# Experts over three groups of tokens, the maxima of three batches among them, and value products in two halves

### What does this kernel compute?

```python
x = x + L0_xattn(layernorm(x), ctx, ctx)      # one head, causal
x = x + L0_ffn(layernorm(x))                  # experts: gelu(x W1[e] + b1[e]) W2[e] + b2[e], gated by the top 2
x = x + L1_xattn(layernorm(x), ctx, ctx)      # 16 heads: softmax(q k^T / sqrt(8)) v, then Wo
x = x + L1_ffn(layernorm(x))                  # relu(x Wq1^T + b1) Wq2^T + b2, weights rounded to -1, 0, 1
```

### Which lines change?

- The experts run over three groups of 512, 256 and 256 tokens; each later use of a half (`queries`, statistics, `add`) goes by group.
- 20 units of maxima, six in group 1 and fourteen in group 2, run between chunks, one to every second chunk; the other 12 run beside slots 1 to 4 and 13 to 20. The six empty slots are gone.
- `values` issues its two key tiles in different slots; the steps after it come a slot later, `outputs` too.
- After the last pair, batches are visited in reverse order within a slot.
- GpSimd fills `v_ext` ahead of the parts of the keys, and VectorE computes the values of the second attention earlier.

```diff
-    GAP = 6
-    SLOTS = range(N + GAP + 12)
+    SLOTS = range(N + 12)
+    GROUPS = ((0, HT), (HT, QT), (HT + QT, QT))
...
-    DURING = {(3, 0): 0, (3, 1): 1, (3, 2): 2, (3, 3): 3, (4, 0): 4, (4, 1): 5, (4, 2): 6, (4, 3): 7, (5, 0): 8, (5, 2): 9, (5, 3): 10,
-              (6, 0): 11, (6, 1): 12, (6, 2): 13, (6, 3): 14, (7, 0): 15}
+    DURING = {(1, 5, 1): 0, (1, 5, 3): 1, (1, 6, 1): 2, (1, 6, 3): 3, (1, 7, 1): 4, (1, 7, 3): 5,
+              (2, 0, 1): 6, (2, 0, 3): 7, (2, 2, 1): 8, (2, 2, 3): 9, (2, 3, 1): 10, (2, 3, 3): 11, (2, 4, 1): 12, (2, 4, 3): 13,
+              (2, 5, 1): 14, (2, 5, 3): 15, (2, 6, 1): 16, (2, 6, 3): 17, (2, 7, 1): 18, (2, 7, 3): 19}
+    INSIDE = len(DURING)
...
-    for n, units in ((15, (16, 17)), (16, (18, 19)), (17, (20, 21)), (18, (22, 23)), (19, (24,)), (20, (25,)), (21, (26,)), (22, (27,)),
-                     (23, (28,)), (24, (29,)), (25, (30,)), (26, (31,))):
-        BESIDE[n] = list(units)
+    for n, unit in zip((1, 2, 3, 4, 13, 14, 15, 16, 17, 18, 19, 20), range(INSIDE, N)):
+        BESIDE[n] = [unit]
...
-                mm(bank[:, c, :], hi, half_of(x2T_hi, h), start=True, stop=False)
...
+                o = bank[:, c, 0:GROUPS[q][1] * P]
+                mm(o, hi, group_of(x2T_hi, q), start=True, stop=False)
+                mm(o, hi, group_of(x2T_lo, q), start=False, stop=False)
+                mm(o, lo, group_of(x2T_hi, q), start=False, stop=True).then_inc(p_z, 1)
...
+            for q in range(1, NGR):
+                for e in range(E):
+                    for c in range(FC):
+                        if e < E - 1:
+                            inner(q, e + 1, c)
+                        elif q < NGR - 1:
+                            inner(q + 1, 0, c)
+                        outer(q, e, e % 2, c)
+                        besides(q, e, c)
...
+            for n in SLOTS:
+                for j in range(2):
+                    if n < N and 2 * n + j >= 3:
+                        scores_T(2 * n + j)
+                    if j == 0 and n % 2 == 1 and 3 <= n < N:
+                        values((n - 3) // 2, 1)
+                if n % 2 == 0 and 2 <= n <= N:
+                    values((n - 2) // 2, 0)
+                if n == N:
+                    values(N // 2 - 1, 1)
+                for u in BESIDE[n]:
+                    maxima(u)
...
+                for b in order(n):
+                    rest(b, n - NG * (b + 1))
...
+                if (q, e, c) == (1, 2, 1):
+                    queries(0, bank[:, 7, :])
+                    ternary(0)
+                if (q, e, c) == (1, 3, 0):
+                    ternary(1)
+                if (q, e, c) == (2, 0, 2):
+                    normalise(acc, xn, HT, 5, QT).then_inc(v_xn, 1)
```

More of the change, by code:

```diff
@@ L46, in build @@
     N = B * NG
-    GAP = 6
-    SLOTS = range(N + GAP + 12)
[L52 to L56, removed]
-    DURING = {(3, 0): 0, (3, 1): 1, (3, 2): 2, (3, 3): 3, (4, 0): 4, (4, 1): 5, (4, 2): 6, (4, 3): 7, (5, 0): 8, (5, 2): 9, (5, 3): 10,
-              (6, 0): 11, (6, 1): 12, (6, 2): 13, (6, 3): 14, (7, 0): 15}
-    BESIDE = {n: [] for n in SLOTS}
-    for n, units in ((15, (16, 17)), (16, (18, 19)), (17, (20, 21)), (18, (22, 23)), (19, (24,)), (20, (25,)), (21, (26,)), (22, (27,)),
-                     (23, (28,)), (24, (29,)), (25, (30,)), (26, (31,))):
-        BESIDE[n] = list(units)
-    PARTS_AT = {1: 1, 19: 2, 27: 3}
-    Q_T, Q_AT = 5, 6
+    SLOTS = range(N + 12)
+    GROUPS = ((0, HT), (HT, QT), (HT + QT, QT))
+    NGR = len(GROUPS)
+    GROUP_OF = (0, None, 1, 2)
+    DURING = {(1, 5, 1): 0, (1, 5, 3): 1, (1, 6, 1): 2, (1, 6, 3): 3, (1, 7, 1): 4, (1, 7, 3): 5,
+              (2, 0, 1): 6, (2, 0, 3): 7, (2, 2, 1): 8, (2, 2, 3): 9, (2, 3, 1): 10, (2, 3, 3): 11, (2, 4, 1): 12, (2, 4, 3): 13,
+              (2, 5, 1): 14, (2, 5, 3): 15, (2, 6, 1): 16, (2, 6, 3): 17, (2, 7, 1): 18, (2, 7, 3): 19}
+    INSIDE = len(DURING)
+    BESIDE = {n: [] for n in SLOTS}
+    for n, unit in zip((1, 2, 3, 4, 13, 14, 15, 16, 17, 18, 19, 20), range(INSIDE, N)):
+        BESIDE[n] = [unit]
+    PARTS_AT = {1: 1, 6: 2, 21: 3}
+    Q_T, Q_AT = 6, 7
     SCALE0 = float(D) ** -0.5
@@ L177, in ffn_bank, with order, group_of @@
             return i if b == B - 1 else 7
+        def order(n):
+            return range(B) if n < N else reversed(range(B))
+        def group_of(t, q):
+            first, n = GROUPS[q]
+            return t[:, first * P:(first + n) * P]
         def half_of(t, h):
@@ L186, in build @@
         d_kz = sem("d_kz")
-        d_qr = [sem(f"d_qr{h}") for h in range(2)]
+        d_qr = [sem(f"d_qr{q}") for q in range(NGR)]
         d_mr = [sem(f"d_mr{b}") for b in range(B)]
@@ L287, in _ @@
             load_maxima(0)
+            load_queries(1)
             load_maxima(1)
[L289 to L292, removed]
+            load_maxima(2)
+            load_queries(2)
+            load_maxima(3)
+            store(0)
+            store(1)
             store(B - 2)
@@ L337, in _ @@
             pool.wait_ge(v_gate, 1)
+            own(nc.gpsimd.memset(v_ext[:], 0.0))
+            nc.gpsimd.memset(v_ext[:, :, :, DK:DK + 1], 1.0).then_inc(c_vz, 1)
             pool.wait_ge(a_k1, 2)
@@ L373, in _ @@
             query_parts(1)
+            power(6)
+            query_parts(2)
             residual(1)
@@ L376, in _ @@
                 for b in range(B):
-                    step = n - END[b]
+                    step = n - NG * (b + 1)
                     if step == 5:
-                        power(6 + b)
+                        power(7 + b)
                         if b:
@@ L478, in _, with inner @@
                 ins.then_inc(p_v1, 1)
-            def inner(h, e, c, first=False):
-                n = (h * E + e) * FC + c
+            def inner(q, e, c, first=False):
+                n = (q * E + e) * FC + c
                 if not first:
                     pe.wait_ge(a_gelu, n - (FC - 1))
-                if h == 0 and c == 0:
+                if q == 0 and c == 0:
                     pe.wait_ge(v_w1lo, e + 1)
@@ L498, in outer, with step @@
                 w = w2_raw[:, bass.ds(e * FC + c, 1), :].rearrange("p a d -> p (a d)")
-                for t in range(HT):
+                last = GROUPS[q][1] - 1
+                for t in range(last + 1):
                     ins = mm(bank[:, 4 + par, t * P:(t + 1) * P], hid[:, par, c, t * P:(t + 1) * P], w,
-                             start=(c == 0 and t == 0), stop=(c == FC - 1 and t == HT - 1))
+                             start=(c == 0 and t == 0), stop=(c == FC - 1 and t == last))
                 if c == FC - 1:
                     ins.then_inc(p_o2, 1)
-            def step(h, e, par, first=False, beside=None):
+            def step(q, e, par, first=False, beside=None):
                 for c in range(FC):
-                    inner(h, e + 1, c)
-                    outer(h, e, par, c, first)
+                    inner(q, e + 1, c)
+                    outer(q, e, par, c, first)
                     if beside:
@@ L530, in ternary_T, with queries_T, queries @@
                 ins.then_inc(p_fwT, 1)
[L532 to L543, removed]
+            def queries_T(q, o):
+                pe.wait_ge(v_xn, 5 + q)
+                first, n = GROUPS[q]
+                for i in range(n):
+                    ins = tr(o[:, i * P:(i + 1) * P], xn[:, first + i, :], ident[:])
+                ins.then_inc(p_x3T, 1)
+            def queries(q, o):
+                pe.wait_ge(a_x3T, q + 1)
+                mm(o, wq[:], group_of(xnT, q), start=True, stop=True).then_inc(p_q1, 1)
             def score(w):
@@ L550, in score @@
                     pe.wait_ge(a_fwT, 2)
-                if w in (2 * N // 2, 2 * N // 2 + 1):
-                    pe.wait_ge(v_o2, 2 * E)
+                if w in (QT * INSIDE, QT * INSIDE + 1):
+                    pe.wait_ge(v_o2, NGR * E)
                 elif w >= 2:
                     pe.wait_ge(v_max, w - 1)
-                if w == QT * NG + QT + 1:
+                if w == QT * NG:
+                    pe.wait_ge(v_q1, 2)
                     pe.wait_ge(a_nm, 1)
-                if g == qt == 0 and b % 2 == 0:
-                    pe.wait_ge(d_qr[b // 2], 16 * TERMS)
+                if g == qt == 0 and b != 1:
+                    pe.wait_ge(d_qr[GROUP_OF[b]], 16 * TERMS)
                 ins = mm(bank[:, score_bank(w), :].rearrange("p (j k) -> p j k", j=2), q_st[0:KROWS, g, b * S + qt * P:b * S + (qt + 1) * P],
@@ L614, in _ @@
                 outer(0, E - 1, 1, c)
[L616 to L642, removed]
-                    for c in range(FC):
-                        outer(1, e, e % 2, c)
-                        beside(c)
@@ L646, in _, with besides @@
-            last7 = [(v_max, QT * N // 2)]
+            def besides(q, e, c):
+                if (q, e, c) == (1, 0, 0):
+                    pe.wait_ge(v_b2, 2)
+                    pe.wait_ge(a_absf, 2)
```

(193 more changed lines are left out.)

58 lines of the change are left out of this document (29 added, 29 removed).

### What does the profiler show before the change?

How to read it: one execution, slowest core, us unless ns; L and a number is a source line. 1 busy time by engine, 2 the same in 40 slices (tenths; PEclk the granted TensorE clock), 3 DMA queues, 4 the chain that set the end, 5 groups by cost and what they waited for, 6 DMA issues and landing times.

```text
span 247.5 us, 4039 instructions
## 1 busy us (share of the span) xinstructions
PE 212.0 (86%) x1488; PEld 149.7 (60%) x1488; DVE 133.3 (54%) x379; ACT 119.8 (48%) x206; POOL 44.3 (18%) x58
## 2 busy tenths in 40 slices
PE   2777889999999599999999899989888787998715
PEld 2356558888888468778777678544424544654514
DVE  0978876412223732676577678621878786115230
ACT  2357375675555335445443435768512148475302
POOL 1620110300039500153000000133210030003030
PEclk9999996899999979999999999999977979999987
DMA  7899333322101455517000000008000000000000
GB/s 191 271 319 268 101 91 103 88 73 66 26 14 47 129 68 74 69 47 83 0 0 0 7 0 0 7 23 106 1 0 1 28 0 0 28 0 4 0 21 21
DMA packets 12225, 14.71 MB, mean 59 GB/s; under 512 B 754, under 2 KB 7456, under 8 KB 12208
## 3 DMA queue, kind: packets, MB, share of 16 engines
q1 hardware_dynamic: 12208, 14.48, 25.5%
HBM read 8.05 MB, written 1.31 MB: 38 GB/s over the span
## 4 chain that ended last, share of the span: by engine, by line
PE 64%; DVE 18%; issue 7%; ACT 5%; POOL 2%; DMA 2%; POOLq 0%; SPq 0%; DVEq 0%; ACTq 0%
PE bank L500 22%; PE bank L668 6%; DVE nm L1085 5%; PE bank L489 5%; PE bank L490 5%; PE bank L491 5%; PE bank L559 4%; ACT area L856 3%; PE bank L586 3%; PE bank L717 3%; DVE xn L916 3%; DMA x_sb<-in_x 2%; POOL rstd L310 2%; DVE st L905 2%; PE bank L676 2%
## 5 line engine op out<-in xcount | busy, mean ns | idle before, releaser
L800 ACT ACTIVATE area<-bank,cols,sc 128x512 f32<-128x512 f32 x64 | 49.5, 777 | 56.1 <-PE bank L491 55.8
L500 PEld LDWEIGHTS bank<-w_raw,area 128*128 128x128 f32 x512 | 69.8, 199 | 9.5 <-issue 0.8
L500 PE MATMUL bank<-w_raw,area 128*128 128x128 f32 (+1 forms) x512 | 70.1, 282 | 0.0
L1085 DVE TENSOR_REDUCE nm<-bank 128x2 f32<-128x512 f32 x64 | 40.8, 686 | 12.4 <-PE bank L559 12.2
L856 ACT ACTIVATE area<-bank 128x512 f32<-128x512 f32 x64 | 34.2, 599 | 22.0 <-PE bank L586 22.0
L1060 DVE SCALAR_TENSOR_TENSOR acc<-bank,lg,acc 128x128 f32<-128x128 f32 x56 | 15.7, 344 | 36.4 <-PE bank L500 31.4
L310 POOL TENSOR_TENSOR rstd<-vps,minus_half 128x4 f32<-128x4 f32 (+1 forms) x10 | 9.1, 909 | 138.7 <-DVE vps L910 138.7
L559 PE MATMUL bank<-k_st,w_raw 96*128 96x512 bf16 x64 | 23.0, 415 | 4.4 <-DVE nm L1085 4.2
L489 PE MATMUL bank<-x2T_hi,w_hi 128*128 128x512 f16 x64 | 25.0, 391 | 0.2 <-DVE x2T_lo L984 0.2
L491 PE MATMUL bank<-x2T_hi,w_lo 128*128 128x512 f16 x64 | 25.0, 391 | 0.0
L490 PE MATMUL bank<-x2T_lo,w_hi 128*128 128x512 f16 x64 | 25.0, 390 | 0.0
(11 more groups left out here) (180 smaller groups left out, 255.8 us busy)
## 6 DMA issues: line engine op xcount, KB each, us to landing
k_st<-part SPq DMA_DIRECT2D x1, 3264.0 KB
w_raw<-in_L_ffn_W SPq DMA_DIRECT2D x1, 2048.0 KB, 9.6
k_st<-k_scr SPq DMA_DIRECT2D x12, 128.0 KB
w_raw<-part SPq DMA_DIRECT2D x12, 128.0 KB, 4.3
k_scr<-part SPq DMA_DIRECT2D x1, 768.0 KB, 3.4
ctx_sb<-in_ctx SPq DMA_DIRECT2D x1, 512.0 KB, 4.0
x_sb<-in_x SPq DMA_DIRECT2D x1, 512.0 KB, 5.3
fw<-in_L_ffn_W SPq DMA_DIRECT2D x2, 256.0 KB, 3.7
```

The source lines that it names most:

```text
L500: ins = mm(bank[:, 4 + par, t * P:(t + 1) * P], hid[:, par, c, t * P:(t + 1) * P], w, start=(c == 0 and t == 0), stop=(c == FC - 1 and t = ...
L800: fn(hid[:, par, c, :], bank[:, c, :], ACT.Gelu, scale=col(DESC), bias=cols[:, bass.ds(R_B1 + e * FC + c, 1)]).then_inc(a_gelu, 1)
L1085: red(nm[:, qt].rearrange("p (j g) -> p j g", j=2)[:, :, u % NG], bank[:, score_bank(w), :].rearrange("p (j k) -> p j k", j=2), AX.X, ALU. ...
```

### What were the times without the change?

| | |
|---|---|
| median of 3 runs | 251.71 us (250.33 to 252.35) |
| the profiled execution's own time | 249.32 us |
| its span in the profile | 247.5 us |
| mean granted TensorE clock | 0.95 |
| TensorE busy | 212.0 us (86%) |
| VectorE busy | 133.3 us (54%) |
| ScalarE busy | 119.8 us (48%) |
| GpSimd busy | 44.3 us (18%) |

### Faster or slower?

Faster: a run takes 5.4% less time than it did.

The changed kernel took 238.84 us (median of 10 runs, 235.86 to 243.39), the kernel before 252.06 us (10 runs, 249.41 to 256.68). The ratio is 0.9462, with a 95% interval of 0.9399 to 0.9525. The ratios in this document leave out executions more than 1.5% above the fastest of their kernel on the same chip, so they differ from the ratios of the medians. The profiled execution took 238.46 us, its span is 236.5 us and its mean granted clock 0.964.

What follows compares the result with a forecast made beforehand. Between experts and end, a pipeline of head pairs nearly bound by TensorE where undisturbed, VectorE the limit in the gap; 251.7 - 9 + 2.5 - 1.5 = 243.7, with the reversed order 243.2 us, range 237 to 249.5.

Steps and rivals of the forecast that it cites:

- the six slots without a pair of heads are gone: Pairs of heads, after pair 15: of 19.2 us without transposed scores, about 9 us is idle time the change can take out.
- The step that was missing: Fill of `v_ext` and VectorE's values of the second attention, moved earlier: the prediction had no term for it.
- Value products in halves: Pairs of heads: value products of 0.5 us instead of 1.05 us shorten ScalarE's wait, 1 to 2 us gained.
- Narrower groups in the experts: Experts: 256-column float16 matmuls with loads hidden, VectorE just keeping up; 2.5 us added as an estimate.
- four more units of maxima: Experts: 20 units for 16 add 1.7 us there, taken from the later stage, so neutral.
- 2.5 us of overhead: Experts: estimate for ternary weights computed between shorter experts, the switch of groups and small waits.
- weight loads stayed hidden: Experts' halved groups: 256-column float16 matmuls with a weight load each, 0.11 us apiece, so the loads stay hidden.
- The rival: 256-token groups: VectorE falls behind, 16 short experts wait 0.7 us each, 11 us, about 254 us; slower by over 1%: 0.08.
- The reversed order in the tail: Tail after the last pair: may give a little more, taking the sum of 243.7 to 243.2 us.

### Why was the prediction right, and which of its steps were not?

The forecast was 243.2 us with a range of 237 to 249.5; the kernel took 238.84 us for 252.06 before, ratio 0.9462 (0.9399 to 0.9525). On a second chip the same pair gave 0.9638 (0.9525 to 0.9750). Direction and range held, the gain was forecast too small, and the range held although one term of about 4 us was missing and others were too large.

**The main cause: the six slots without a pair of heads are gone.** Of the 11.0 us between the two profiled executions, 10.3 lie in the stage of the pairs. The prediction said that no transposed score was issued for 19.2 us, that TensorE had about 10 us of work in that time, and that 9 us could be taken out. This was the right step and roughly the right size. With the old order of slots and units put back into the changed kernel, all else kept, it took 247.27 us and its ratio to the kernel before was 0.9956 (0.9879 to 1.0033) where the changed kernel had 0.9638: 3.2%, about 8 us. With six empty slots alone, no slot with two units of maxima and 20 units still among the experts, it took 247.17 us with a ratio of 0.9892 (0.9744 to 1.0040), and the pairs of heads took 67.6 us for 60.8. So the empty slots cost 6.8 us by themselves; that the units stood two to a slot cost nothing that these times show (247.27 us with it, 247.17 without). With six empty slots alone VectorE was busy for 11.05 of 13 us around the gap and no exponential ran for 11.5 us. The maxima need VectorE's time wherever they stand; in a slot with a pair it passes beside the transposed scores and exponentials, in a slot without one TensorE and ScalarE have only the maxima and the later steps of a finished batch (ScalarE was busy for 3.74 of the 13 us). The rest of the 10.3 us is not explained by the slots: with the old slots put back the pairs still took 67.1 us for the 71.1 before. The first 16 pairs, from their first exponential to their last, took 22.1 us there and 25.8 before, most likely since the last experts' chunks between which they start are shorter; this was not tried alone.

**The step that was missing: the values computed earlier.** The prediction gave nothing to the move of the fill of `v_ext` ahead of the keys' parts and of VectorE's values ahead of the experts' loop. The profile's page showed no large wait there, since it is a single one: TensorE idle for 2.48 us at 85 us, then a chunk and a half at half clock that took 1.4 us more (4.8 us from the first matmul to the `b2` products, 3.5 in the changed kernel). With this part alone the kernel before went to 246.04 us, ratio 0.9899 (0.9823 to 0.9975), and the stage of the first 512 tokens from 49.1 to 44.1 us. This is the second cause of the gain: 2.5 us by the ratio, 3.9 us by the wait and the half clock behind it, 5.0 us by the stage, of which 1.1 us fit a clock of 0.72 for 0.83 from 40 to 50 us, nearly all before the moved fill starts (48.3 us). It is about what the forecast fell short by (4.4 us), but that the two sizes agree is partly luck: the slots gave 6.8 to 8 us for the forecast 9, and the halves and the reversed order, forecast at 2 us together, gave nothing that was measured.

The chain of waits shows a part of it that is easily missed: VectorE's cast of the second half's inputs took 1.90 us there and 0.42 us with the early values, and it ended 0.3 us after GpSimd's fill of `v_ext` (78.92 to 82.43 us) did. The values stand behind this cast in VectorE's order, so the fill held them up through the cast; its own end, 82.97 us with the last part, was before they began at 83.36 us. The Trainium skill, page "SBUF — State Buffer", section "SBUF: two separate sides", says that VectorE in its faster modes and GpSimd take turns on a shared pair of ports, and that the later one waits for the whole instruction of the other; this trace agrees. VectorE's timeline:

```profile
80.81 1.90 DVE L983 CAST x2T_hi<-xnT 128x512 f16<-128x512 f32 x1
```

for the kernel before, and with the early values alone:

```profile
80.67 0.42 DVE L983 CAST x2T_hi<-xnT 128x512 f16<-128x512 f32 x1
```

**Value products in halves: forecast 1 to 2 us, no gain measured.** With whole value products the changed kernel took 237.02 us for 237.95, ratio to the kernel before 0.9566 (0.9478 to 0.9654) against 0.9638 (0.9525 to 0.9750). With the old slots put back, where the first 16 pairs run without maxima beside them, they took 22.1 us with halves and 22.5 with whole products. ScalarE's waits there were split into shorter ones, as forecast (none over 0.61 us, for 1.00 with whole products), but the pairs did not get faster by as much: TensorE was busy for 4.5 to 4.7 of every 5 us there, so the pace is near its own work, which the prediction also said. A gain of some tenths of a us is not excluded.

**Narrower groups in the experts: forecast 1.7 us for four more units of maxima and 2.5 us of overhead, measured 3.7 us.** From the `b2` products to the last expert product the changed kernel took 69.1 us for 65.4. The steady part ran as forecast: float16 matmuls of 256 columns come at 0.11 us (0.27 us each with their tail, at 96.47, 96.58 and 96.69 us in the trace), so weight loads stayed hidden, and a unit came every 1.98 us. The rival, that VectorE falls behind in each of the 16 short experts and the time becomes 254 us, did not come: the longest wait of TensorE for an add was 1.46 us, once, at the end.

**The reversed order in the tail: forecast "a little more", no gain measured.** From the last transposed score to the end it took 21.9 us, 20.9 before. The steps of the last batch are the same in both traces; the 1.0 us is clock, since the last 16 float32 products took 3.10 us for 2.40 and two transposes 0.68 us for 0.42, at a mean granted clock of 0.69 (225 to 236 us) for 0.84 (236 to 247 us). With the early values alone, in the old order, the tail took 21.9 us as well. The reversed order was not tried alone.

One loss was not foreseen: in both traces of the changed kernel TensorE ran at half clock for about 5 us after the experts (granted clock 0.50 and 0.51 from 160 to 165 us), following waits of 1.46 and 1.08 us with little work between. So did the run with six empty slots alone, after waits of 1.47 and 1.08 us. By the Trainium skill, page "TensorE: Matmul & The Clock Gate", section "What's actually happening", a monitor sets the clock from how busy TensorE has been, at one of two levels; the traces agree in that much, 0.50 being 1.2 GHz of 2.4. With whole value products the one trace has a clock of 1.00 there, after waits of 1.47 and 0.65 us, so what tips it stays open.

### What carries over to other kernels?

A software pipeline that leaves slots empty so that a side job can catch up pays for them on the other engines (here 6.8 us for six slots, in which VectorE was busy for 11.05 of 13 us); look for room for the side job one stage earlier, even if that stage has to be cut finer, and check that its fixed costs (here weight loads for 256 columns) stay hidden. Go through every moved line of a diff and look up the one wait at its old place, since a single wait of 2.5 us, with half clock behind it, never reaches the list of costliest groups. Shortening the waits of an engine that is not the limit gained nothing measurable here.

### What did the runs show of the hardware?

- A VectorE cast (128x512, float32 to float16) took 0.42 us, and 1.90 us when it started under a GpSimd memset; it ended 0.3 us after the memset. In the changed kernel the subtraction behind it, with two inputs in SBUF, took 2.50 us beside a GpSimd subtraction (79.80 to 81.99 us), and 0.69 us in the run with the early values alone.
- In both traces of the changed kernel, and with six empty slots alone, TensorE's granted clock was at or near half for about 5 us after waits of 1.46 or 1.47 and 1.08 us; in a trace with waits of 1.47 and 0.65 us it stayed at 1.00.
- The wait of TensorE for one and the same DMA of query parts was 0.58 us in one trace of the changed kernel, not seen in a second, and 2.03, 2.81 and 4.31 us in three variants of it.
- The same program's time moves with the granted clock from run to run, and not only with it: the kernel before took 245.63 us at 0.965, 250.01 at 0.966 and 254.11 at 0.932 on one chip. Differences of 1% between kernels of this length need their stages compared, not only their times.
